# A down projection written as Strassen's seven products per pair of token tiles

### Which function is being tuned?

```python
def _weight_quant(w):            # ternary: -1, 0, 1 times one scale
    scale = 1.0 / jnp.clip(jnp.mean(jnp.abs(w)), 1e-05)
    return jnp.clip(jnp.round(w * scale), -1.0, 1.0) / scale
def _act_quant(x):               # integers -128..127 times one scale per token
    scale = 127.0 / jnp.clip(jnp.max(jnp.abs(x), axis=-1, keepdims=True), 1e-05)
    return jnp.clip(jnp.round(x * scale), -128.0, 127.0) / scale
def _bitlinear(x, w):
    return jnp.einsum('bsi,oi->bso', _act_quant(x), _weight_quant(w))
# x: (8, 2048, 1024); w_gate, w_up: (4096, 1024); w_down: (1024, 4096)
x = _layernorm(x + attention(x, w_qkv, w_out))     # 16 causal heads with rotary embedding
gate = jax.nn.silu(_bitlinear(x, w_gate))
up = _bitlinear(x, w_up)
x = _layernorm(x + _bitlinear(gate * up, w_down))
```

### What does the change do?

The down projection of two neighbouring tiles (256 tokens) becomes a two by two block product: the rows are the two tiles, the inner dimension is cut in halves of 16 blocks, the output in halves of 512 columns. It is computed by seven products of 16 matmuls instead of eight. VectorE makes the three sums and two differences of activation blocks that the products need (`mix`), in f16. GpSimd makes the five sums and differences of weight blocks once, in fp8; together with two plain weight blocks they are stored to DRAM (`d_td`), and each product loads its weights from there, 1 MB in rows of 8 KB, into one of three buffers, by GpSimd's DMA queue, 56 loads in all. VectorE adds each product, with its sign and scale, into the one or two of the four output blocks that it goes to (`read`, 12 per pair, where there were 4). The lag grows from four tiles to six, so that three pairs are left behind the sixteenth tile.

```diff
+    d_td = nc.dram_tensor("tds", [7, 128, 8 * 1024], FP8, kind="Internal").ap()
...
         TG = at("TG", o_xT, [128, 8, 4096], FP8)
-        TD = at("TD", o_V, [128, 32, 1024], FP8)
         TU = at("TU", o_ring, [128, 8, 4096], FP8)
         wo = at("wo", o_wqk, [128, 8, 1024], BF16)
+        TS = [at("TS", o_V + i * 8 * K, [128, 16, 512], FP8) for i in range(3)]
+        tdst = [at("tdst", o_V + i * 9 * K, [128, 9 * 1024], FP8) for i in range(2)]
+        hq = at("hq", o_V + 24 * K, [128, 8, 512], F16)
...
+        AQ = [[at("AQ", o + i * 4 * K, [128, 16, 128], F16) for i in range(n)] for o, n in ((o_E, 5), (o_xT, 7), (o_ring, 7))]
+        AQ[0] += [at("AQ", o_tail + (16 + 4 * i) * K, [128, 16, 128], F16) for i in range(2)]
         y1 = [at("y1", o_pb + i * 4 * K, [128, 1024], F32) for i in range(2)]
-        yr = [at("yr", o_pb + (2 + i) * 4 * K, [128, 1024], F32) for i in range(2)]
-        o_tail = o_ring + 32 * K
+        yr = [[at("yr", o + i * 4 * K, [128, 1024], F32) for i in range(2)] for o in (o_QK + 16 * K, o_pb + 8 * K)]
...
-        LAGD = 4
+        LAGD = 6
+        NPAIR = NT // 2
+        SET_OF = (0,) * 6 + (1, 2)
+        DUNIT = [5 * x // 2 for x in range(16)]
+
+        SLOT_OF = (2, 3, 1, 0, 5, 6, 4)
+        A_OF = (0, 3, 4, 5, 1, 2, 6)
+        A_NEED = (1, 2, 5, 6, 7, 9, 8)
+
+        GOES = (((0, 1, 1), (1, 1, 1)), ((0, 0, 1), (1, 0, 1)), ((0, 0, 1), (1, 1, 1)), ((0, 0, -1), (0, 1, 1)),
+                ((0, 0, 1),), ((1, 0, 1), (1, 1, -1)), ((1, 1, 1),))
+        READS = [sum(len(g) for g in GOES[:k]) for k in range(8)]
+        S_BANKS = (AV[0], AV[1], SU)
...
+        def prods_after(t, n):
+
+            p = (t - LAGD) // 2
+            if t < LAGD or n % 2 == 0:
+                return []
+            if t % 2 == 0:
+                return [(p, n // 2)]
+            return [(p, 4 + n // 2)] if n < 7 else []
...
-            def down(t, dst, last):
-                order = [(kc, hf) for kc in range(32) for hf in range(2)]
-                if last:
-                    order = [(kc, hf) for hf in range(2) for kc in range(32)]
-                for kc, hf in order:
-                    if kc == 0:
-                        if t == 0:
-                            sy.wait_ge(s_ao, 32)
-                        elif t < NT - LAGD:
-                            sy.wait_ge(s_ev, 2 * (t - 1) + hf + 1)
-                        elif t == NT - LAGD:
-                            sy.wait_ge(s_sg, 8 * NT)
-                        else:
-                            sy.wait_ge(s_ev, 2 * (t - 2) + hf + 1)
-                    if kc % 8 == 0:
-                        sy.wait_ge(s_hT, 4 * t + kc // 8 + 1)
-                    if kc % 2 == 0:
-                        sy.wait_ge(s_td, kc // 2 + 1)
-                    ins = e.matmul(dst[hf], hqT[:, kc, :], TD[:, kc, hf * 512:(hf + 1) * 512],
-                                   start=(kc == 0), stop=(kc == 31))
-                    if kc % 8 == 7 and hf == 1:
-                        ins.then_inc(s_dn, 1)
-                    elif kc == 31:
-                        ins.then_inc(s_dh, 1)
-
-            for t in range(NT + LAGD):
-                td = t - LAGD
-                if t < NT:
-                    if t + 2 < NT:
-                        outproj(t + 2, 0, range(8))
-                    for n in range(8):
-                        gate_up(t, n)
-                        if n == 1 and t + 2 < NT:
-                            outproj(t + 2, 1, range(8))
-                    if td >= 0:
-                        down(td, AV, False)
+            def product(p, k):
+                y = 7 * p + k
+                sy.wait_ge(s_A, 9 * p + A_NEED[k])
+                sy.wait_ge(s_ts_in[y % 3], 16 * (y // 3 + 1))
+                if y < 2:
+                    sy.wait_ge(s_ao, 32)
+                elif y == 2:
+                    sy.wait_ge(s_ln, 32)
                 else:
-                    down(td, AV if (t - NT) % 2 else G, td == NT - 1)
+                    sy.wait_ge(s_wa, READS[7] * ((y - 3) // 7) + READS[(y - 3) % 7 + 1])
+                for kc in range(16):
+                    ins = e.matmul(S_BANKS[y % 3], AQ[SET_OF[p]][A_OF[k]][:, kc, :], TS[y % 3][:, kc, :],
+                                   start=(kc == 0), stop=(kc == 15))
+                ins.then_inc(s_prod, 1)
+
+            for t in range(NT):
+                if t + 2 < NT:
+                    outproj(t + 2, 0, range(8))
+                for n in range(8):
+                    gate_up(t, n)
+                    if n == 1 and t + 2 < NT:
+                        outproj(t + 2, 1, range(8))
+                    for p, k in prods_after(t, n):
+                        product(p, k)
+            for p in range(NPAIR - LAGD // 2, NPAIR):
+                for k in range(7):
+                    product(p, k)
...
-            def hconv(t, g):
-                if t:
-                    sy.wait_ge(s_dn, 4 * (t - 1) + g + 1)
-                on(e.tensor_scalar(hqT[:, g * 8:(g + 1) * 8, :].rearrange("p a b -> p (a b)"),
-                                   hraw[:, g * 8:(g + 1) * 8, :].rearrange("p a b -> p (a b)"), -RND16, None,
-                                   ALU.add), s_hr[g], 16 * (t + 1)).then_inc(s_hT, 1)
...
+            def to_int(p, i):
+                A = flat(AQ[SET_OF[p]][i])
+                on(e.tensor_scalar(A, A, -RND16, None, ALU.add), s_hr[i + 4 * SET_OF[p]],
+                   32 * (1 if SET_OF[p] else p + 1)).then_inc(s_A, 1)
+
+            def mix(p, k):
+
+                a, b, c, d, x5, x6, x7 = [flat(A) for A in AQ[SET_OF[p]]]
+                if k in (2, 3, 6) and 0 < p and SET_OF[p] == 0:
+                    sy.wait_ge(s_prod, 7 * (p - 1) + k + 1)
+                if k == 2:
+                    ins = on(e.tensor_tensor(x5, a, d, ALU.add), s_A, 9 * p + 2)
+                elif k == 3:
+                    ins = on(e.tensor_tensor(x6, a, b, ALU.add), s_A, 9 * p + 3)
+                elif k == 4:
+                    ins = on(e.tensor_tensor(b, b, d, ALU.subtract), s_A, 9 * p + 6)
+                elif k == 6:
+                    ins = on(e.tensor_tensor(x7, c, a, ALU.subtract), s_A, 9 * p + 4)
+                else:
+                    ins = on(e.tensor_tensor(c, c, d, ALU.add), s_A, 9 * p + 8)
+                ins.then_inc(s_A, 1)
+
+            def read(p, k):
+
+                for i, (tok, hf, sign) in enumerate(GOES[k]):
+                    t = 2 * p + tok
+                    y = half(yr[p % 2][tok], hf)
+                    sy.wait_ge(s_yr[2 * (p % 2) + tok], 16 * (p // 2 + 1))
+                    b = before_read(k, (tok, hf))
+                    if b:
+                        sy.wait_ge(s_wa, READS[7] * p + b)
+                    on(e.scalar_tensor_tensor(y, S_BANKS[(7 * p + k) % 3], (dsc if sign > 0 else ndsc)[:, t:t + 1], y,
+                                              ALU.mult, ALU.add), s_prod, 7 * p + k + 1).then_inc(s_wa, 1)
+                for i, (tok, hf, sign) in enumerate(GOES[k]):
+                    if not any((tok, hf) == g[:2] for m in range(k + 1, 7) for g in GOES[m]):
+                        t = 2 * p + tok
+                        link(on(e.bn_stats(cols2(t, 6 * hf, 6), half(yr[p % 2][tok], hf)),
+                                s_wa, READS[7] * p + READS[k] + i + 1))
...
+                    if t >= LAGD and t % 2 == 0:
+                        m = n
+                        if m == 0:
+                            to_int(p, 0)
+                            to_int(p, 3)
+                        elif m == 1:
+                            to_int(p, 1)
+                            to_int(p, 2)
+                        elif m == 2:
+                            read(p, 0)
+                            mix(p, 2)
+                        elif m == 3:
+                            mix(p, 3)
+                        elif m == 4:
+                            read(p, 1)
+                            mix(p, 4)
+                        elif m == 5:
+                            mix(p, 6)
+                        elif m == 6:
+                            read(p, 2)
+                        elif m == 7:
+                            mix(p, 5)
+                        if t > LAGD and n == 0:
+                            norm2(t - LAGD - 1)
+                    elif t >= LAGD:
+                        if n == 0:
+                            read(p, 3)
+                        elif n == 2:
+                            read(p, 4)
+                            stats2(2 * p)
+                        elif n == 4:
+                            read(p, 5)
+                            norm2(2 * p)
+                        elif n == 6:
+                            read(p, 6)
+                            stats2(2 * p + 1)
...
+            for i in range(8):
+                B21, B22, X1, X3, X4, X6, X7, B11, B12 = [tdst[i % 2][:, s * 1024:(s + 1) * 1024] for s in range(9)]
+                sy.wait_ge(s_td, 2 * i + 2)
```

(293 more changed lines are left out.)

16 lines of the change are left out of this document (8 added, 8 removed).

### Where does the old version spend its time?

How to read it: one execution, slowest core, us unless ns; L and a number is a source line. 1 busy time by engine, 2 the same in 40 slices (tenths; PEclk the granted TensorE clock), 3 DMA queues, 4 the chain that set the end, 5 groups by cost and what they waited for, 6 DMA issues and landing times.

```text
span 1201.9 us, 22438 instructions; the slowest of 8 cores (1190.9 to 1201.9 us)
## 1 busy us (share of the span) xinstructions
PE 1119.8 (93%) x8816; PEld 512.6 (43%) x8838; DVE 706.6 (59%) x999; ACT 603.4 (50%) x815; POOL 119.4 (10%) x186
## 2 busy tenths in 40 slices
PE   3998998999888877999999999999999999999998
PEld 1443443444434433444444444444444444444443
DVE  2368787687777734688874544544544544543343
ACT  3336687888787887244443334334333333332400
POOL 2011134123231330000000000000000000000000
PEclk9999899999999999999999999999999999999999
DMA  9999989967999885567784453444443433332572
GB/s 280 314 330 330 273 284 336 321 232 227 308 312 304 255 296 159 186 187 213 221 200 111 97 123 97 97 123 97 99 121 97 102 92 97 77 99 71 119 145 78
DMA packets 152983, 225.56 MB, mean 188 GB/s; under 512 B 108144, under 2 KB 112368, under 8 KB 137520
## 3 DMA queue, kind: packets, MB, share of 16 engines
q1 hardware_dynamic: 149040, 214.28, 61.3%
q0 software_dynamic: 3840, 9.84, 2.8%
HBM read 148.19 MB, written 46.53 MB: 162 GB/s over the span
## 4 chain that ended last, share of the span: by engine, by line
PE 75%; DMA 9%; ACT 8%; POOL 4%; issue 2%; DVE 2%; SPq 0%; POOLq 0%; DVEq 0%
PE sc L775 37%; PE av L797 16%; ACT E L876 7%; PE pj L611 6%; PE pj L729 5%; PE av L704 4%; PE sc L657 4%; PE sc L797 2%; DMA ring<-wqk 2%; DMA ring<-wg 2%; DMA ring<-wv 2%; POOL E L1232 2%; POOL swp L1213 2%; PE su L704 2%; DMA ring<-wu 1%
## 5 line engine op out<-in xcount | busy, mean ns | idle before, releaser
L876 ACT ACTIVATE E<-sc 128x1024 bf16<-128x1024 f32 (+1 forms) x288 | 264.6, 979 | 50.8 <-PE sc L657 50.7
L899 ACT ACTIVATE sg<-sc,st 128x512 bf16<-128x512 f32 x128 | 87.8, 686 | 331.1 <-PE sc L775 331.0
L775 PE MATMUL sc<-TU,xqT 128*128 128x512 fp8e4 x1024 | 241.9, 379 | 0.0
L775 PE MATMUL sc<-TG,xqT 128*128 128x512 fp8e4 x1024 | 241.9, 379 | 0.0
L797 PE MATMUL av<-TD,hqT 128*128 128x512 fp8e4 x896 | 195.7, 379 | 0.0
L1121 DVE TENSOR_TENSOR h<-sc,sg 128x512 f32<-128x512 f32 x128 | 88.4, 691 | 162.5 <-PE sc L775 153.8
L611 PE MATMUL pj<-xT,wqk 128*64 128x512 bf16 (+1 forms) x928 | 133.0, 398 | 21.4 <-DVE xT L964 20.9
L775 PEld LDWEIGHTS sc<-TU,xqT 128*128 128x128 bf16 x1024 | 100.2, 98 | 120.8
L775 PEld LDWEIGHTS sc<-TG,xqT 128*128 128x128 bf16 x1024 | 100.2, 98 | 120.8
L797 PEld LDWEIGHTS av<-TD,hqT 128*128 128x128 bf16 x896 | 87.7, 98 | 105.7
L704 PE MATMUL av<-E,V 128*32 128x256 bf16 (+2 forms) x2432 | 100.0, 274 | 22.1 <-POOL E L1232 14.3
(11 more groups left out here) (88 smaller groups left out, 872.1 us busy)
## 6 DMA issues: line engine op xcount, KB each, us to landing
ring<-wg SPq DMA_DIRECT2D x28, 1024.0 KB, 17.0
ring<-wu SPq DMA_DIRECT2D x28, 1024.0 KB, 12.3
ring<-wd SPq DMA_DIRECT2D x16, 1024.0 KB, 11.7
dstg<-wd SPq DMA_DIRECT2D x16, 1024.0 KB, 6.6
hqs<-hq SPq DMA_DIRECT2D x64, 256.0 KB, 3.0
ring<-wqk SPq DMA_DIRECT2D x8, 1024.0 KB, 13.5
ring<-xu SPq DMA_DIRECT2D x8, 1024.0 KB, 25.5
swp<-QK POOLq DMA_DIRECT2D x64, 128.0 KB, 8.6
```

Of the source, the lines that this page charges most:

```text
L775: ins = e.matmul(bank[n % 2], xqT[t % 2][:, kc, :], W[:, n, kc * 512:(kc + 1) * 512], start=(kc == 0), stop=(kc == 7))
L876: on(e.activation(E[s % NE][:, :, a:z], SC[s % 2][:, :, a:z], AF.Exp, bias=-CSTAB, scale=0.125), s_sc, s + 1).then_inc(s_exp, 1)
L899: on(e.activation(sg[n % 2], G[n % 2], AF.Silu, scale=col(t, 19)), s_g, i + 1).then_inc(s_sg, 1)
```

### How long did it take before?

| what | value |
|---|---|
| median of three runs | 1206.29 us (1205.73 to 1206.93) |
| the profiled execution | 1203.49 us, span 1201.9 us |
| TensorE matmuls busy | 1119.8 us (93%), 8816 instructions |
| VectorE busy | 706.6 us (59%) |
| ScalarE busy | 603.4 us (50%) |
| GpSimd busy | 119.4 us (10%) |
| bytes moved by DMA | 225.56 MB, mean 188 GB/s |
| span of the eight cores | 1190.9 to 1201.9 us |

### Faster or slower?

Change in run time: +6.2%.

The changed kernel took 1281.47 us (median of four executions, 1274.29 to 1294.92) against 1206.32 us before; the ratio is 1.0619, with a 95% interval of 1.0575 to 1.0662. It is slower by 6%. The profiled execution took 1283.42 us, its span is 1281.8 us.

What follows compares the result with a forecast made beforehand. The prediction took TensorE to bound the second phase and DMA its end: 1206.3 - 27.6 (fewer matmuls) + 12 (DMA at the end) + 2 (VectorE there) = 1192.7 us, given as 1193 us, range 1180 to 1209 us.

Steps and rivals of the forecast that it cites:

- The saving of 27.6 us from 128 fewer matmuls: Second phase, on TensorE's path that sets the end: 8 x 16 matmuls removed at 0.216 us each save 27.6 us.
- While gate and up run it is saved in full: Second phase beside gate and up: a product every 12 us or so, three buffers cover 6.6 us loads, nothing lost.
- The sum of DMA time at the end, 84 us: Last three pairs: loads 56 us plus old traffic 28 us exceed 72.5 us of matmuls, losing some 12 us.
- 56 us forecast: At the end: about 18 loads of 1 MB at 336 GB/s need 56 us of all DMA engines.
- The other traffic: At the end: transposes, residuals and outputs for six tiles take 28 us of the DMA engines.
- The way to the other side that was named: At the end: 12.3 us landings make products 5.25 us, 110 us in all, kernel about 1216 us; slower had chance 0.11.
- VectorE did not matter: VectorE has room beside gate and up; at the end 24.5 us per pair against TensorE's 24.2 adds perhaps 2 us.

### Why was the prediction wrong?

It forecast 1193 us (1180 to 1209) and a chance of 0.84 for faster; the kernel took 1281.5 us, 75 us more than before.

**The main cause.** In the changed kernel the 1 MB weight loads and the transposing DMAs of the activations are in flight at once, and together they cost more than one after the other. With neither (plain copies in place of the transposes, and only the first three loads) the kernel takes 1190.3 us; all loads add 25.5 us, the transposes 23.4 us, and the two together another 40 us on top. In the last stage, after gate and up, eight transposes took 60 us on the slowest core beside the loads and 13 us when the loads were left out; holding the last 18 loads back until the transposes were done made the kernel some 16 us faster, although TensorE then stood idle for 42.7 us. The 89 us of the three terms, less the 15 us that the kernel is faster with neither, are the measured loss of some 74 us.

**The saving of 27.6 us from 128 fewer matmuls was right in kind.** A product took 3.45 us as forecast, and with loads and transposes both left out the kernel was 1.2% faster than before (ratio 0.988), 15 us. In that run's profile 8.2 us of the rest are six short waits of the products for VectorE's conversions, and the first phase of its slowest core ended 4.5 us later than in the profile before; the cores of one execution differ by more than that (473 to 491 us), so this part is chance.

**"While gate and up run it is saved in full" was wrong.** This stretch lasted 638 us, against 641 us before, though its some 2825 matmuls need 610 us at 0.216 us each. The step that failed was to look only at products in full swing, where loads indeed hide (TensorE was busy for 278.3 of the 280 us from 720 to 1000 us). The start was left out: the first three loads go out together with the first pair's transposes, and TensorE waited 16.25 us for the first load; its first product then took 5.4 us instead of 3.45, with a granted clock of 0.79 of full speed over these 40 us, between the levels of 1.2 and 2.4 GHz. With plain copies instead of transposes that wait was 1.9 us, and the stretch took 620 us.

**The sum of DMA time at the end, 84 us, failed on two counts;** the end took 160 us. The loads were well sized: 56 us forecast, and 69.5% of 83 us, that is 58 us, measured for 18 loads in the run that held them back behind the transposes. The other traffic was put at 28 us, without a working. It was 50 us even without the loads (55% of 91 us), and the kernel before already showed 40 us for four tiles (0.53 of the 75 us of its own last stage). And the sum itself was wrong: 58 and 50 are 108 us, but the packets' times came to 154 us (0.96 of 160). Shares of time on an engine were added as if a transpose held it for as long in company as alone. It did not: the packets of SyncE's queue, with eight or nine transposes, took 44.5 us of the engines' time (73.0% of 61 us) beside the loads, and 11.1 us (79.6% of 14 us) with eight and no load. Beside the loads the two queues came to 119% of the time, so packets of both were in hand on an engine at once, and part of the 44.5 us is presumably waiting and not work.

**The way to the other side that was named had the right form and was too small.** It let each buffer turn once in a product plus a landing, with a landing of 12.3 us, which gave 110 us for the end. In the first 60 us of the last stage a load landed in 18.6 us, over the whole stage in 8.2 us in the median, and TensorE waited 32.2 us for loads there. The larger part had no term: what stands behind the transposes on SyncE's queue. TensorE waited 35.2 us there for VectorE's reads: 24.4 us because the residuals came late (VectorE waited 25.5 us for them), and 10.8 us because the read stood in VectorE's order behind a conversion that waited for its transposes. The clock came on top, 0.81 of full speed over the stage against 0.98 before: after a long wait a product took up to 6.0 us instead of 3.45, and TensorE was busy for 84.0 us with work of 72.5. These three, with 2.4 us of wait for a conversion and some 6 us after the last product, make up the 160 us.

**VectorE did not matter**, as forecast: 68.8 us of work in a stage of 160 us, and the same work fitted into 91 us when the loads were gone.

What stays open is why the meeting costs so much. It is not GpSimd's software queue (last loads on ScalarE's hardware queue: 1282.6 us, eight transposes in 64 us). Halving the loads' packets to 4 KB brought nothing in all (1283.2 us, eight transposes in 55 us), though it shortened the first meeting; packets smaller still weren't tried. The transposes' own packets are small, about 250 bytes each (1.72 MB in 6914 packets), where the plain copies moved rows of 2 KB, so the runs don't tell whether it is the transposing or the many small packets that suffers beside the loads. Whether other cores' loads on the same memory have a part in it wasn't tried either.

### What carries over to other kernels?

Before adding a stream of loads to a stage, take the DMA share of exactly that stage and not only its GB/s: a stage with transposing DMAs is fuller than its bytes say, and shares of transposes and bulk loads do not add, they grow. Weights that are moved from resident to streamed must be judged where the compute engine has no other work between two uses: here a load per 12 us was hidden, and one per 3.45 us was not. If loads and transposes must share a stage, try to put them one after the other, and try to keep short urgent transfers off the queue that carries the transposes (the latter wasn't run here).

### What did the runs show of the hardware?

- Eight transposing DMAs of 256 KB held SyncE's queue for 13.0 us with no load beside them (12 to 14 us on all cores) and for 60.2 us beside seven 1 MB loads on the slowest core (24 to 55 us on the others); eight plain copies of the same bytes took 4.3 us to issue beside the loads. SyncE itself was held up: single transposes occupied its queue for up to 21 us.
- After waits the clock was low for a while: in the first stretch of the last stage (1126 to 1186 us) the granted clock was 0.77 of full speed. In the whole stage the products behind TensorE's long waits (3.4 to 24.4 us) took 4.9 to 6.0 us instead of 3.45.
- GpSimd's sums of 128x1024 fp8 elements took 2.0 to 2.6 us each, and some of VectorE's instructions of the same stretch took longer than before, in the mean: the first step of making down weights ternary 1665 ns instead of 1279 (single ones up to 3.0 us), the scaling of a tile 964 instead of 823 (one took 2.6 us, the others 0.8). The Trainium skill, SBUF — State Buffer, Who interferes with whom, says that some VectorE instructions and GpSimd's lock each other out of a shared pair of ports for a whole instruction. The longer times agree with it; no run here took GpSimd's sums away, and they stood on no path that set the end.
